# Half of a key spread moved from DMA copies to GpSimd, with new instruction orders

### What does this kernel compute?

```python
x = x + tanh(g_xattn[0]) * performer_attention(layernorm(x), ctx, ctx)
x = x + tanh(g_ffn[0]) * rwkv_channel_mix(layernorm(x))
# second attention, with the context as "x" and the tokens as "cls"
kv = (ctx @ w_kv).reshape(B, Nx, 2, H, D)          # H = 16, D = 8
q = (layernorm(x) @ w_q).reshape(B, N, H, D)
attn = softmax(einsum('bhnd,bhmd->bhnm', q, k) * SCALE)
gate = 0.5 * mean(ctx @ w_la) + 0.5 * max(ctx @ w_la)
attn2 = softmax(gate * attn)
attn = w * attn2 + (1 - w) * attn
x = x + tanh(g_xattn[1]) * (einsum('bhnm,bhmd->bnhd', attn, v) @ w_proj + b_proj)
x = x + tanh(g_ffn[1]) * bitlinear_ffn(layernorm(x))
```

### Which lines change?

In `spread` the sync queue copies heads 0 to 3 and 8 to 11 alone. A new GpSimd stage, `masked`, writes the blocks of heads 4 to 7 and 12 to 15: four passes over `kT`, each times a column of `bm`, which is 1 on the partitions of heads h and h + 8 and 0 elsewhere. VectorE makes `bm` in the setup and clears half of `kX` only. `scores` waits for the copies and for `masked`. The loads of six weights move from ScalarE's queue to the sync queue, and the setup of TensorE, VectorE and the sync queue is reordered. Several waits are dropped or moved (`with_bias` gets one for `X3`, `attend1` loses its own for `x2b`), and the stage lists of all engines are written anew.

```diff
@@ sync queue @@
             def spread(g):
                 at(sp, s("kTs"), g.k + 1)
                 at(sp, s("sc"), g.k * 4 - 4)
-                for h in range(H):
+                for h in (0, 1, 2, 3, 8, 9, 10, 11):
                     sp.dma_start(kX[g.p][8 * h:8 * h + 8, h % 8, :, :].rearrange("p b m -> p (b m)"),
-                                 kT[g.p][8 * h:8 * h + 8, :]).then_inc(s(f"kX{g.p}"), 16)
+                                 kT[g.p][8 * h:8 * h + 8, :]).then_inc(s(f"kXd{g.p}"), 16)
...
             rows(0)
+            load(G[0])
+            sp.dma_start(wkv[:, :], w_kv).then_inc(s("wk_in"), 16)
+            for i in range(2):
+                sp.dma_start(wla[:, i, :], w_la).then_inc(s("wk_in"), 16)
+            sp.dma_start(wqn[:, :], w_q).then_inc(s("w1_in"), 16)
+            sp.dma_start(wpr[:, :], w_proj).then_inc(s("w1_in"), 16)
+            sp.dma_start(bpr[:, :], b_proj.partition_broadcast(P)).then_inc(s("w1_in"), 16)
...
@@ GpSimd @@
+            def masked(g):
+
+                at(pool, s("kTs"), g.k + 1)
+                for h in range(4, 8):
+                    pool.tensor_scalar(kX[g.p][:, h, :, :].rearrange("p b m -> p (b m)"), kT[g.p][:, :], bm[:, h:h + 1],
+                                       None, ALU.mult).then_inc(s("kX"), 1)
...
             def with_bias(g):
+
+                at(pool, s("X3"), g.k - 1)
+                at(pool, s("X2"), g.k + 1)
...
@@ VectorE @@
             for t in kX:
-                v.memset(t[:, :, :, :], 0.0).then_inc(s("kXz"), 1)
+                v.memset(t[:, 0:4, :, :], 0.0).then_inc(s("kXz"), 1)
...
+            v.wait_ge(s("bones"), 1)
+            v.tensor_tensor(bm[:, :], bones[:, 0, 0:8], bones[:, 0, 8:16], ALU.add).then_inc(s("bm"), 1)
...
@@ TensorE @@
             def scores(g, u):
 
                 if u == 0:
-                    at(pe, s(f"kX{g.p}"), g.half * 256 + 256)
+                    at(pe, s(f"kXd{g.p}"), g.half * 128 + 128)
                 if u == 0:
                     at(pe, s("QT"), g.k + 1)
+                    at(pe, s("kX"), g.k * 4 + 4)
...
```

More of the change, by code:

```diff
@@ L474, in _ @@
             act.dma_start(rrep[:, :], feats.unsqueeze(0).to_broadcast([H, DH, MF])).then_inc(s("r_in"), 16)
-            for i in range(2):
-                act.dma_start(wla[:, i, :], w_la).then_inc(s("wk_in"), 16)
-            act.dma_start(wkv[:, :], w_kv).then_inc(s("wk_in"), 16)
             act.dma_start(gains[:, 0:2], g_xattn.partition_broadcast(P)).then_inc(s("g_in"), 16)
@@ L534, in keys @@
             def keys(g):
-                at(act, s(f"kX{g.p}"), g.half * 256)
+                at(act, s(f"kXd{g.p}"), g.half * 128)
                 at(act, s("pKV"), g.k + 1)
@@ new lines, in _ @@
+            first(G[0], 0); veC(G[1]); attend0_den(G[2]); gated_G(G[0], 0); attend0_rec(G[2]); nbC(G[1])
+            attend0_num(G[2]); least(G[0], 1); causal(G[3], 0); gated(G[0], 1); stB(G[2]); shift(G[0], 1); mvB(G[2])
+            veB(G[2]); nbB(G[2]); first(G[0], 1); causal(G[3], 1); gated_G(G[0], 1); largest(G[1], 0); less(G[1], 0)
+            token_mix(G[2]); causal(G[3], 2); causal(G[3], 3); least(G[1], 0); mix(G[0], 0); largest(G[1], 1)
+            shift(G[1], 0); less(G[1], 1); ffn0(G[2]); stC(G[2]); least(G[1], 1); attend0(G[3]); mvC(G[2]); veC(G[2])
@@ new lines, in _ @@
+            second(G[0], 0); attend0_den(G[3]); attend0_rec(G[3]); attend0_num(G[3]); shift(G[1], 1); causal(G[4], 0)
+            nbC(G[2]); stB(G[3]); mvB(G[3]); gated(G[1], 0); first(G[1], 0); veB(G[3]); causal(G[4], 1)
+            gated_G(G[1], 0); mix(G[0], 1); second(G[0], 1); nbB(G[3]); chunk_A(2); token_mix(G[3]); causal(G[4], 2)
+            causal(G[4], 3); gated(G[1], 1); first(G[1], 1); attend1(G[0]); stD(G[0]); mvD(G[0]); ffn0(G[3])
+            veD(G[0]); largest(G[2], 0); less(G[2], 0); gated_G(G[1], 1); nbD(G[0]); stC(G[3]); quant_max(G[0])
@@ new lines, in _ @@
+            quant_clip(G[0]); mvC(G[3]); mix(G[1], 0); attend0(G[4]); attend0_den(G[4]); veC(G[3]); quant_rec(G[0])
+            attend0_rec(G[4]); largest(G[2], 1); attend0_num(G[4]); causal(G[5], 0); second(G[1], 0); nbC(G[3])
+            stB(G[4]); less(G[2], 1); mvB(G[4]); causal(G[5], 1); mix(G[1], 1); quant_kh(G[0]); second(G[1], 1)
+            veB(G[4]); least(G[2], 0); shift(G[2], 0); nbB(G[4]); gated(G[2], 0); gated_G(G[2], 0); least(G[2], 1)
+            first(G[2], 0); ffn_h(G[0], 0); causal(G[5], 2); shift(G[2], 1); chunk_A2(2); ffn_hu(G[0], 0)
@@ new lines, in _ @@
+            token_mix(G[4]); ffn_hmax(G[0], 0); attend1(G[1]); ffn_hscale(G[0], 0); ffn_h(G[0], 1); ffn_hrec(G[0], 0)
+            causal(G[5], 3); ffn_hs(G[0], 0); stD(G[1]); ffn_hu(G[0], 1); gated(G[2], 1); ffn_hmax(G[0], 1)
+            first(G[2], 1); gated_G(G[2], 1); ffn_hscale(G[0], 1); ffn_hrec(G[0], 1); mvD(G[1]); largest(G[3], 0)
+            ffn0(G[4]); veD(G[1]); less(G[3], 0); ffn_hs(G[0], 1); stC(G[4]); mvC(G[4]); ffn_out(G[0], 0); veC(G[4])
+            nbD(G[1]); least(G[3], 0); largest(G[3], 1); quant_max(G[1]); nbC(G[4]); quant_clip(G[1])
@@ new lines, in _ @@
+            ffn_out(G[0], 1); quant_rec(G[1]); attend0(G[5]); less(G[3], 1); attend0_den(G[5]); causal(G[6], 0)
+            mix(G[2], 0); quant_kh(G[1]); attend0_rec(G[5]); second(G[2], 0); attend0_num(G[5]); stB(G[5]); mvB(G[5])
+            shift(G[3], 0); gated(G[3], 0); causal(G[6], 1); veB(G[5]); first(G[3], 0); ffn_h(G[1], 0); nbB(G[5])
+            gated_G(G[3], 0); mix(G[2], 1); ffn_hu(G[1], 0); second(G[2], 1); ffn_hmax(G[1], 0); least(G[3], 1)
+            ffn_hscale(G[1], 0); shift(G[3], 1); ffn_hrec(G[1], 0); token_mix(G[5]); ffn_hs(G[1], 0); ffn_h(G[1], 1)
@@ new lines, in _ @@
+            causal(G[6], 2); causal(G[6], 3); gated(G[3], 1); first(G[3], 1); ffn_hu(G[1], 1); ffn_hmax(G[1], 1)
+            gated_G(G[3], 1); ffn_hscale(G[1], 1); ffn_hrec(G[1], 1); ffn_hs(G[1], 1); attend1(G[2]); stD(G[2])
+            mvD(G[2]); veD(G[2]); largest(G[4], 0); nbD(G[2]); less(G[4], 0); quant_max(G[2]); ffn_out(G[1], 0)
+            quant_clip(G[2]); quant_rec(G[2]); quant_kh(G[2]); ffn0(G[5]); least(G[4], 0); largest(G[4], 1)
+            stC(G[5]); ffn_out(G[1], 1); attend0(G[6]); less(G[4], 1); attend0_den(G[6]); attend0_rec(G[6])
@@ new lines, in _ @@
+            ffn_hscale(G[2], 1); mvD(G[3]); veD(G[3]); ffn_hrec(G[2], 1); ffn_hs(G[2], 1); causal(G[7], 2)
+            causal(G[7], 3); nbD(G[3]); gated(G[4], 1); gated_G(G[4], 1); quant_max(G[3]); first(G[4], 1)
+            largest(G[5], 0); quant_clip(G[3]); quant_rec(G[3]); ffn_out(G[2], 0); less(G[5], 0); ffn0(G[6])
+            least(G[5], 0); largest(G[5], 1); quant_kh(G[3]); ffn_out(G[2], 1); less(G[5], 1); attend0(G[7])
+            stC(G[6]); attend0_den(G[7]); mix(G[4], 0); attend0_rec(G[7]); shift(G[5], 0); attend0_num(G[7])
@@ new lines, in _ @@
+            attend1(G[4]); stD(G[4]); causal(G[8], 2); causal(G[8], 3); stC(G[7]); gated(G[5], 1); first(G[5], 1)
+            mvC(G[7]); veC(G[7]); largest(G[6], 0); nbC(G[7]); gated_G(G[5], 1); less(G[6], 0); mvD(G[4])
+            ffn_out(G[3], 0); veD(G[4]); attend0(G[8]); attend0_den(G[8]); least(G[6], 0); attend0_rec(G[8])
+            nbD(G[4]); attend0_num(G[8]); ffn_out(G[3], 1); largest(G[6], 1); stB(G[8]); less(G[6], 1)
+            quant_max(G[4]); mvB(G[8]); quant_clip(G[4]); mix(G[5], 0); second(G[5], 0); veB(G[8]); shift(G[6], 0)
@@ new lines, in _ @@
+            ffn_hrec(G[6], 0); nbC(G[9]); ffn_h(G[6], 1); gated(G[8], 0); ffn_hu(G[6], 1); mvB(G[10])
+            ffn_hmax(G[6], 1); veB(G[10]); gated_G(G[8], 0); ffn_hscale(G[6], 1); ffn_hrec(G[6], 1); ffn_hs(G[6], 0)
+            ffn_hs(G[6], 1); first(G[8], 0); nbB(G[10]); gated(G[8], 1); causal(G[11], 0); gated_G(G[8], 1)
+            first(G[8], 1); token_mix(G[10]); causal(G[11], 1); largest(G[9], 0); ffn_out(G[6], 0); less(G[9], 0)
+            causal(G[11], 2); ffn_out(G[6], 1); causal(G[11], 3); largest(G[9], 1); attend1(G[7]); less(G[9], 1)
@@ new lines, in _ @@
+            ffn_h(G[7], 0); gated(G[9], 1); nbB(G[11]); first(G[9], 1); gated_G(G[9], 1); ffn_hu(G[7], 0)
+            ffn_hmax(G[7], 0); ffn_hscale(G[7], 0); causal(G[12], 2); causal(G[12], 3); attend1(G[8]); ffn_h(G[7], 1)
+            ffn_hrec(G[7], 0); ffn_hu(G[7], 1); stD(G[8]); token_mix(G[11]); ffn_hs(G[7], 0); mvD(G[8]); veD(G[8])
+            ffn_hmax(G[7], 1); largest(G[10], 0); ffn_hscale(G[7], 1); less(G[10], 0); nbD(G[8]); ffn_hrec(G[7], 1)
+            ffn0(G[11]); quant_max(G[8]); ffn_hs(G[7], 1); largest(G[10], 1); ffn_out(G[7], 0); quant_clip(G[8])
@@ new lines, in _ @@
+            quant_rec(G[8]); least(G[10], 0); mix(G[9], 0); second(G[9], 0); attend0(G[12]); less(G[10], 1)
+            attend0_den(G[12]); ffn_out(G[7], 1); attend0_rec(G[12]); quant_kh(G[8]); stC(G[11]); shift(G[10], 0)
+            attend0_num(G[12]); mix(G[9], 1); mvC(G[11]); veC(G[11]); second(G[9], 1); stB(G[12]); mvB(G[12])
```

(195 more changed lines are left out.)

980 lines of the change are left out of this document (378 added, 602 removed).

### What did one profiled run look like?

One profiled execution on the slowest core, in us unless ns is written; L12 is line 12 of the kernel. 1 busy time (PEld: TensorE's weight loads), 2 busy tenths in 40 slices (PEclk: granted clock), 3 DMA queues, 4 the chain that ended last, 5 costly groups with the idle time before them and its releaser, 6 DMA issues.

```text
span 611.9 us, 17871 instructions
## 1 busy us (share of the span) xinstructions
PE 494.3 (81%) x7269; PEld 348.6 (57%) x7269; DVE 445.2 (73%) x1237; ACT 351.7 (57%) x735; POOL 283.7 (46%) x339
## 2 busy tenths in 40 slices
PE   5789988958889898956969889969896997884844
PEld 2247655745747566734747566737674765562622
DVE  6554567675857897993948888957988799582864
ACT  2332374554846676754656667757685877453663
POOL 5113237351745455652546355634654657171631
PEclk9955589787969697996979897978898999676865
DMA  7501110120101010110111001101000000000000
GB/s 205 157 16 45 41 34 13 37 59 3 25 23 28 26 46 10 33 36 22 32 32 38 10 24 32 30 8 39 18 28 10 5 18 9 11 13 8 11 9 18
DMA packets 35057, 19.28 MB, mean 32 GB/s; under 512 B 6304, under 2 KB 34848, under 8 KB 34976
## 3 DMA queue, kind: packets, MB, share of 16 engines
q1 hardware_dynamic: 33536, 17.78, 10.8%
q10 hardware_dynamic: 1440, 0.36, 0.3%
HBM read 9.74 MB, written 2.10 MB: 19 GB/s over the span
## 4 chain that ended last, share of the span: by engine, by line
PE 41%; DVE 26%; SPq 9%; issue 9%; ACT 9%; DMA 3%; POOL 2%; POOLq 0%; ACTq 0%; DVEq 0%
SPq L244 9%; PE MC L1585 6%; PE SP L1553 5%; PE TP L1562 5%; PE FP L1479 3%; PE FP L1483 3%; PE FP L1496 3%; DVE WT L1002 3%; PE MA L1508 3%; DVE emn L1065 2%; DMA kX<-kT 2%; DVE call L1056 2%; DVE ffn L1164 2%; PE MA L1523 2%; DVE mx L1045 1%
## 5 line engine op out<-in xcount | busy, mean ns | idle before, releaser
L1562 PE MATMUL TP<-ident,call 128*128 128x128 f32 x512 | 86.0, 303 | 3.3 <-POOL call L399 2.3
L1585 PEld LDWEIGHTS MC<-Vc,ET 128*64 128x64 f32 x2048 | 72.6, 151 | 22.0 <-issue 8.8
L1585 PE MATMUL MC<-Vc,ET 128*64 128x25 f32 x2048 | 79.3, 228 | 4.0 <-DVE X L1130 1.6
L1553 PE MATMUL SP<-kX,QT 64*64 64x512 f32 x256 | 44.7, 774 | 45.7 <-DMA kX<-kT 32.6
L1045 DVE TENSOR_REDUCE mx<-SP 128x16 f32<-128x1024 f32 x32 | 39.0, 1219 | 56.0 <-PE SP L1553 55.8
L1562 PEld LDWEIGHTS TP<-ident,call 128*128 128x128 f32 x512 | 64.0, 155 | 25.6 <-issue 15.0
L399 POOL TENSOR_TENSOR call<-call,Gs 128x1024 f32<-128x1024 f32 x32 | 60.8, 1901 | 19.7 <-DVE Gs L1094 19.0
L361 POOL TENSOR_SCALAR ft<-ft 128x512 f32<-128x512 f32 x64 | 40.3, 629 | 53.9 <-ACT ft L568 49.9
L387 POOL TENSOR_TENSOR call<-call,rsh 128x1024 f32<-128x1024 f32 x32 | 60.8, 1901 | 6.9 <-DVE rsh L1078 6.7
L633 ACT ACTIVATE ET<-TP 128x512 f32<-128x512 f32 x64 | 37.2, 594 | 32.5 <-PE TP L1562 32.3
L1496 PE MATMUL FP<-ft 32*64 32x64 f32 x2048 | 44.2, 245 | 9.5 <-DVE WT L1002 7.0
(11 more groups left out here) (208 smaller groups left out, 1110.7 us busy)
## 6 DMA issues: line engine op xcount, KB each, us to landing
Cd<-in_ctx SPq DMA_DIRECT2D x32, 128.0 KB, 2.8
kX<-kT SPq DMA_DIRECT2D x256, 8.0 KB
call<-in_ctx SPq DMA_DIRECT2D x4, 512.0 KB, 8.0
xall<-in_x SPq DMA_DIRECT2D x4, 512.0 KB, 4.2
cz<-cT SPq DMA_DIRECT2D x64, 32.0 KB, 1.9
cz<-csq SPq DMA_DIRECT2D x64, 32.0 KB, 1.8
out_x<-X SPq DMA_DIRECT2D x16, 128.0 KB, 1.9
ffn<-in_L_ffn_w_gate SPq DMA_DIRECT2D x1, 256.0 KB, 4.5
```

The source lines that it names most:

```text
L1553: last = mm(SP_[64 * j:64 * j + 64, 512 * hh:512 * hh + 512].rearrange("p (h m) -> p h m", m=64), QT[64 * hh:64 * hh + 64, 2 * u + j, :], ...
L1562: last = pe.transpose(TP[:, c:c + P], src[:, c:c + P], ident[:, :])
L1585: last = mm(MC[64 * j:64 * j + 64, c + 32 * q:c + 32 * q + 25], weights[:, q, 64 * j:64 * j + 64], Vc[g.p][:, 2 * u + j, q, 0:25], start=T ...
```

### What were the times without the change?

| what | before |
| --- | --- |
| time, median of 3 runs | 611.78 us (610.39 to 616.86) |
| the profiled execution: time, span | 613.66 us, 611.9 us |
| TensorE busy | 494.3 us (81%) |
| VectorE busy | 445.2 us (73%) |
| ScalarE busy | 351.7 us (57%) |
| GpSimd busy | 283.7 us (46%) |
| mean granted TensorE clock | 0.826 of full speed |

### What did the forecast say?

Bound by the recurring latency of sixteen sync-queue copies between keys and scores. Of 28 us off the chain some 22 are kept, plus 2 for setup and orders: 612 - 24 = 588 us, range 569 to 612.

### Faster or slower?

Faster: a run takes 10.4% less time than it did.

| what | before | after |
| --- | --- | --- |
| time, median | 611.09 us (607.59 to 616.86, 4 runs) | 545.83 us (544.61 to 549.86, 4 runs) |
| the profiled execution: time, span | 613.66 us, 611.9 us | 549.86 us, 547.3 us |
| TensorE busy | 494.3 us | 454.3 us |
| TensorE's span that is not busy | 117.6 us | 93.0 us |
| GpSimd busy | 283.7 us | 341.3 us |

The kernel is faster: the ratio is 0.896, with a 95% interval of 0.889 to 0.903. (Ratios, and the times given for the experiments, are of fast runs alone, those within 1.5% of the fastest run of the same kernel in its series, so they can differ a little from the medians of all runs in this table.) The gain of 65 us is far beyond the 24 us that were forecast. Of the 64.6 us between the two spans, 40.0 are TensorE's busy time, for the same matmuls (25 of their 7,269 records are missing after), and 24.6 its idle time.

A forecast was written before the change was run, and what follows sets the result against it.

The forecast's parts named there:

- What binds: From keys to scores in every group of four sequences: sixteen sync-queue copies, 12.6 us, bind the kernel; TensorE waits 32.6 us.
- The copies' term: Sync queue, keys to scores: eight issues fewer save 5.5 us per group; half the queue's 57 us on the chain, 28, goes.
- Not all of 28 us is kept: TensorE busy 81%, VectorE 73%: next waits (softmax, normalizations) come forward, so some 22 us are kept.
- Add 2 for setup and orders: Setup and stage orders: 2 us gained; smaller memset and earlier loads give a microsecond or two, dropped waits were mostly implied.
- GpSimd's passes run beside the copies and cost nothing: GpSimd, 46% busy: four passes per group, 1.3 us a group, about 20 us in all, beside the copies and done first.
- strongest way to a slower kernel: GpSimd's in-order list: a pass waiting for keys delays work behind it, net loss 2 us per group; near 622 us.

### Why was the prediction wrong?

The main cause of the gain is that eight of the sixteen copies are gone. With eight copies and nothing in place of the others the old orders took 558.2 us instead of 609.4, and the new orders 530.9 instead of 578.8, so this brings some 50 us. The new orders, with their loads and setup, come second: 26 us with sixteen copies (578.8 against 604.8) and 27 with eight (530.9 against 558.2). GpSimd's passes cost 15 us of this in the new orders (545.8 against 530.9). From the 604.8 us of the kernel before that stood beside these runs, this leads to 604.8 - 26 - 48 + 15 = 546 us.

- **What binds: right.** The prediction said that the copies from keys to scores, 12.6 us per group, hold TensorE up, and that TensorE pays outright. With neither copies nor passes the old orders took 553.6 us instead of 604.8; the spread cost them 51 us.
- **The copies' term: failed, for it left the clock out.** It took half of the sync queue's 57 us on the chain, 28 us, and some 50 came. The waiting was sized well: with eight copies fewer in the new orders TensorE's idle time fell from 110.0 to 81.7 us, by 28. But the sum priced a wait by its length alone and put the slower work behind it at nothing. In the same pair TensorE's busy time for the same 7,269 matmuls fell too, from 466.2 to 450.9 us; in the kernel before, after 8.0 us of idling, TensorE ran at a granted clock of 0.50, and the scores of a half group took 1.98 us instead of 1.09. (The prediction also counted 32.6 us of waits for the copies and left out 12.9 us that the trace calls "issue" but that end as the copies land.)
- **"Not all of 28 us is kept": right in kind, and outweighed.** The next waits were to come forward and take 6 us. Over the whole change TensorE's idle time ahead of the scores fell from 45.5 to 2.8 us and its idle time in all by 24.6, so some 18 us of other idle time did come forward, with the passes' share in it. But the larger part of the gain is that TensorE became faster: 40.0 us of the 64.6 between the spans are its busy time for the same matmuls, with the mean granted clock at 0.894 instead of 0.826. How much of the gain the clock makes by itself was not tried apart, since no run changed it alone.
- **"Add 2 for setup and orders": failed as badly.** The orders were worth 26 and 27 us beside sixteen and eight copies, and 22 with neither copies nor passes (531.1 against 553.6), so they are not just a fit to the shorter spread. Under the new orders with sixteen copies TensorE's idle time fell from 117.6 to 110.0 us and its busy time from 494.3 to 466.2. Where nothing was spread its idle time hardly changed (84.2 and 82.8 us), and its busy time fell by 24.6 us with the clock at 0.931 instead of 0.888: by these totals the pauses lie otherwise rather than being fewer. Up to the first scores the new lists, loads and setup had 7.8 us of this with sixteen copies (75.8 against 83.6) and 1.7 where nothing was spread. Which engine's list did it, and what the dropped waits and the moved loads add, stays open, as they were changed together.
- **GpSimd's passes run beside the copies and cost nothing: failed, twice.** A pass took 933 ns where 315 were estimated, 58.6 us in all instead of 20. And the engine's share of busy time told nothing of their price. With eight copies replaced by passes in the old orders, each group's passes at the first place behind its keys, the kernel took 594.6 us, some 36 more than without the passes: they held 7% of the chain, ahead of the roots of the normalizations. This is near to what the prediction named as its strongest way to a slower kernel, work held up behind a pass in GpSimd's list. There the pass was to hold it up by waiting for its keys; here GpSimd waited for the keys 3.5 us in the whole kernel, and the 3.6 us that a group's passes run did it. The orders written for the passes keep the price to 15 us. They mostly put the passes behind the roots instead of ahead of them: ScalarE's wait for the second normalization is 11.5 us after the change, against 31.7 with the passes in the old list. Without the passes it is 8.6 us in the new orders and 19.0 in the kernel before. Another place for them in the old list was not tried.

That wait in the kernel after, and then in the new orders with eight copies and no passes (engine line waited for: total us, times, longest us):

```profile
ACT y_B L517 <- DVE nb_B L944: 11.5, 9, 3.0
```

```profile
ACT y_B L517 <- DVE nb_B L944: 8.6, 9, 1.7
```

### What carries over to other kernels?

Here a wait of TensorE cost its length and the slow clock behind it, so where waits recur in every group, count those that end with the suspect whether or not the profile names it, and look at the granted clock and the busy time after them. Work moved to an engine with idle time is priced by what stands behind it in that engine's list, not by the idle share: place it behind the short operations that others wait for. A change of orders was worth 22 to 27 us here and cannot be put down as a small term without a reason; where it comes with another change, give it a wide range of its own.

### What did the runs show of the hardware?

A GpSimd pass over 128x256 float32 with a multiplier per partition read from memory took 933 ns on average, and one over 128x512 with two constants 622 ns, so that an element took three times as long. What in the pass makes it slow was not tried.

A small VectorE operation can last as long as the GpSimd operation beside it: the 128x2 `nb_B` took between 148 and 1,856 ns in the kernel after. With the passes put into the old orders one took from 125.36 to 127.22 us while GpSimd's 128x1024 subtraction ran from 125.30 to 127.20 us. That the one holds the other is read from the two times, and no run took it apart. "SBUF — State Buffer", section "Who interferes with whom", of the Trainium skill says that a VectorE instruction with two inputs in SBUF contends with a GpSimd instruction that reads SBUF, that the ports they share are an exclusive lock, and that the order of issue decides which of the two is blocked. This trace agrees: GpSimd's instruction started 0.06 us ahead, and VectorE's ended at 127.22 us against 127.20.

The lines of these, from the timeline of GpSimd with the passes put into the old orders (start us, us, what):

```profile
124.59 0.73 POOL L338 TENSOR_TENSOR rs_B<-ve_B,mhalf 128x2 f32<-128x2 f32 x1
125.30 1.90 POOL L397 TENSOR_TENSOR call<-call,rsh 128x1024 f32<-128x1024 f32 x1
```

and from the instructions of VectorE's line in the kernel after (duration ns min/median/max):

```profile
L944 DVE SCALAR_TENSOR_TENSOR nb_B<-mv_B,rs_B x16: 148/596/1856, 55.5 to 459.5; 128x2 f32<-128x2 f32 x16
```
